# The seventh of eight batches: its 29 key and value pieces dealt differently over the 19 steps, its context loads and turns a step later

**Profiler page.** How to read it: one execution, slowest core, us unless ns; L and a number is a source line. 1 busy time by engine, 2 the same in 40 slices (tenths; PEclk the granted TensorE clock), 3 DMA queues, 4 the chain that set the end, 5 groups by cost and what they waited for, 6 DMA issues and landing times.

```text
span 1268.5 us, 19957 instructions
## 1 busy us (share of the span) xinstructions
PE 1208.1 (95%) x6397; PEld 1039.4 (82%) x6398; DVE 919.0 (72%) x1333; ACT 740.3 (58%) x1164; POOL 468.9 (37%) x335
## 2 busy tenths in 40 slices
PE   6889999999999999999999989988999899999997
PEld 5778888898898898898898779777877788887886
DVE  4567787777777777777777757775889844688885
ACT  4556666666666566566666645654325445687781
POOL 3325555445445445545535541564432300000002
PEclk9999999999999999999999999999999999999999
DMA  8247667667757667657657762925277446699983
GB/s 191 64 125 211 170 173 217 180 166 201 193 167 202 182 169 212 179 163 217 186 158 201 201 159 56 221 51 100 67 299 241 169 153 218 201 337 348 361 311 108
DMA packets 268787, 238.74 MB, mean 188 GB/s; under 512 B 74880, under 2 KB 215584, under 8 KB 268720
## 3 DMA queue, kind: packets, MB, share of 16 engines
q1 hardware_dynamic: 266112, 232.84, 64.2%
q0 software_dynamic: 1280, 4.20, 1.0%
q10 hardware_dynamic: 1344, 1.05, 0.3%
HBM read 170.42 MB, written 67.60 MB: 188 GB/s over the span
## 4 chain that ended last, share of the span: by engine, by line
PE 60%; DVE 10%; issue 10%; POOL 7%; DMA 5%; ACT 4%; SPq 2%; DVEq 0%; ACTq 0%; POOLq 0%
PE ps_turn L167 7%; PE ps_turn L169 7%; PE ps_turn L168 7%; POOL PTb L573 5%; PE ps_out L1101 3%; PE ps_scores L1089 3%; PE ps_out L2453 3%; PE ps_out L2455 3%; PE ps_out L2454 3%; PE ps_scores L2429 3%; PE ps_scores L2427 3%; POOL cT_lo L557 3%; PE ps_scores L2428 3%; PE ps_scores L167 2%; PE ps_scores L169 2%
## 5 line engine op out<-in xcount | busy, mean ns | idle before, releaser
L573 POOL TENSOR_TENSOR PTb<-PTr,PTb 128x896 fp32r<-128x896 f32 (+1 forms) x112 | 222.1, 1983 | 334.1 <-ACT PTb L726 334.1
L717 ACT ACTIVATE ps_scores<-ps_scores,stat 128x896 f32<-128x896 f32 (+1 forms) x112 | 101.0, 902 | 174.1 <-DVE stat L904 173.9
L767 DVE SCALAR_TENSOR_TENSOR Ks<-ps_turn,bkc,Ks 64x384 fp32r<-64x384 f32 (+2 forms) x224 | 141.8, 633 | 63.3 <-ACT Ks L611 58.4
L169 PE MATMUL ps_turn<-cT_hi,Wkv_lo 128*128 128x384 f32 (+2 forms) x448 | 153.6, 343 | 0.0
L167 PE MATMUL ps_turn<-cT_hi,Wkv_hi 128*128 128x384 f32 (+2 forms) x448 | 153.5, 343 | 0.0
L168 PE MATMUL ps_turn<-cT_lo,Wkv_hi 128*128 128x384 f32 (+2 forms) x448 | 153.4, 342 | 0.0
L557 POOL TENSOR_TENSOR cT_lo<-cT_raw,cT_hi 128x384 fp32r<-128x384 f32 (+2 forms) x124 | 127.0, 1045 | 65.2 <-ACT cT_hi L601 64.8
L917 DVE STREAM_TRANSPOSE Tt<-ps_scores 128x896 f32<-128x896 f32 (+1 forms) x112 | 115.8, 1034 | 46.8 <-ACT ps_scores L717 30.2
L167 PE MATMUL ps_turn<-Wkv_hi,cT_hi 128*128 128x512 f32 (+1 forms) x364 | 142.9, 392 | 0.5 <-DVE Ks L767 0.5
L169 PE MATMUL ps_turn<-Wkv_hi,cT_lo 128*128 128x512 f32 (+1 forms) x364 | 142.9, 393 | 0.0
L168 PE MATMUL ps_turn<-Wkv_lo,cT_hi 128*128 128x512 f32 (+1 forms) x364 | 142.9, 393 | 0.0
(11 more groups left out here) (425 smaller groups left out, 2694.7 us busy)
## 6 DMA issues: line engine op xcount, KB each, us to landing
wu_raw<-in_L_ffn_W_dram SPq DMA_DIRECT2D x64, 1024.0 KB, 6.5
p_groups<-Tt SPq DMA_DIRECT2D x224, 112.0 KB, 3.0
PTr<-p_groups SPq DMA_DIRECT2D x56, 448.0 KB, 3.5
p_groups<-Tt SPq DMA_DIRECT2D x224, 96.0 KB, 2.8
PTr<-p_groups SPq DMA_DIRECT2D x56, 384.0 KB, 3.5
raw<-in_ctx_dram SPq DMA_DIRECT2D x64, 192.0 KB, 3.5
raw<-in_ctx_dram SPq DMA_DIRECT2D x30, 256.0 KB, 4.7
raw<-in_ctx_dram SPq DMA_DIRECT2D x32, 160.0 KB
```

Source lines behind the costliest of these rows:

```text
L169: last = nc.tensor.matmul(out_ap, sl, mh, start=False, stop=(i == len(pairs) - 1))
L573: nc.gpsimd.tensor_tensor(PTb[m % 2][:, 1, :, 0:cols], PTr[m % 2][:, :, 0:cols], f32(PTb[m % 2][:, 0, :, 0:cols]), ALU.subtract).then_inc( ...
L767: ins = nc.vector.scalar_tensor_tensor(out=Ks[c][64:128, j, o:o + wide], in0=acc[64 * h:64 * h + 64, 0:wide], scalar=bkc[:, j:j + 1], in1= ...
```

**Old kernel.**

| | before |
|---|---|
| median of 3 runs (lowest to highest) | 1271.82 us (1269.88 to 1272.77) |
| the profiled execution: its time, its span | 1270.32 us, 1268.5 us |
| TensorE busy in the span | 1208.1 us (95%) |
| VectorE, ScalarE, GpSimd busy | 919.0, 740.3, 468.9 us (72, 58, 37%) |
| share of the chain that ended last: TensorE, VectorE, GpSimd, DMA, ScalarE | 60, 10, 7, 5, 4% |
| granted clock, mean | 0.995 |

**Computes.**

```python
q = (x @ Wq + bq).reshape(B, N, H, hd).transpose(0, 2, 1, 3)
kv = (ctx @ Wkv + bkv).reshape(B, K, 2, H, hd).transpose(2, 0, 3, 1, 4)
k, v = (kv[0], kv[1])
attn = jnp.einsum('bhnd,bhkd->bhnk', q * SCALE, k)
attn = jax.nn.softmax(attn, axis=-1)
out = jnp.einsum('bhnk,bhkd->bhnd', attn, v)
...
x = x + _L0_xattn_ref(_layernorm(x, axis=-1), ctx_1024, ...)
```

**Change tried.** Only batch 6 differs. The pieces of its steps go from 1, 1, 2, 2, 2, 2, 2, 2 and 1, 1, 2, 1, 1, 2, 1, 1, 2, 1, 2 to 1, 1, 2, 1, 1, 2, 1, 2 and 1, 2, 2, 2, 2, 2, 2, 1, 1, 2, 1: 11 in place of 14 in the first eight steps, 14 in place of 10 in the eight steps after them, 4 in place of 5 in the last three. The three pieces that leave the first half make values of the second chunk; they are first read in step 11. Eight of the batch's sixteen context blocks are turned one step later, and the loads behind them are issued one step later.

```diff
--- before.py
+++ after.py
@@ -53,9 +53,9 @@
     LAG = 3
     PAIRS = 2 * NP
     SLOTS_BATCH = {False: (1, 1, 2, 2, 2, 2, 2, 2) + (1, 1, 2, 2, 2, 2, 2, 3),
-                   True: (1, 1, 2, 2, 2, 2, 2, 2) + (1, 1, 2, 1, 1, 2, 1, 1, 2, 1, 2)}
+                   True: (1, 1, 2, 1, 1, 2, 1, 2) + (1, 2, 2, 2, 2, 2, 2, 1, 1, 2, 1)}
     BLOCK_STEPS = {False: ((1, 1, 2, 2, 5, 5, 6, 6), (1, 1, 2, 2, 5, 5, 6, 6)),
-                   True: ((1, 1, 2, 2, 5, 5, 6, 6), (1, 1, 2, 2, 6, 6, 7, 7))}
+                   True: ((1, 1, 2, 2, 6, 6, 7, 7), (2, 2, 3, 3, 6, 6, 7, 7))}
     SETTLED = 2
     TURNS_UNIT = 2 * NP
     TURNS_FIRST = KC
@@ -323,8 +323,9 @@
 
         for last in (False, True):
             slots = SLOTS_BATCH[last]
-            assert len(slots) == PAIRS + LAG * last and sum(slots) == KV_BATCH and sum(slots[:NP]) == PIECES[1]
-            assert sum(slots[:LAG]) <= KC and sum(slots[NP:NP + LAG]) <= KC
+            assert len(slots) == PAIRS + LAG * last and sum(slots) == KV_BATCH 
+            assert PIECES[1] - SUBS[1][1][1] <= sum(slots[:NP]) <= PIECES[1] <= sum(slots[:NP + LAG - 1])
+            assert sum(slots[:LAG]) <= KC and sum(slots[:NP + LAG]) <= PIECES[1] + KC
 
         def blocks_at(g, last):
 
@@ -486,19 +487,22 @@
                             load_blocks(sp, b + 1, 0, 0, (0, 1))
                         elif g == 3:
                             load_blocks(sp, b + 1, 0, 0, (2, 3))
-                        elif g == 6:
+                        elif g == 6 + last:
                             sp.wait_ge(sem("ctx_turned"), ctx_before(b, 1))
                             load_blocks(sp, b + 1, 0, 1, (0, 1))
-                        elif g == 7:
+                        elif g == 7 + last:
                             load_blocks(sp, b + 1, 0, 1, (2, 3))
                         elif g == NP + 2:
 
                             sp.wait_ge(sem("o_summed"), n0 + NP + 1)
-                            load_blocks(sp, b + 1, 1, 0, (0, 1))
+                            if not last:
+                                load_blocks(sp, b + 1, 1, 0, (0, 1))
                             store_outputs(sp, b, 0, False)
                         elif g == NP + 3:
-                            load_blocks(sp, b + 1, 1, 0, (2, 3))
+                            load_blocks(sp, b + 1, 1, 0, (0, 1) if last else (2, 3))
                         elif g == NP + 4:
+                            if last:
+                                load_blocks(sp, b + 1, 1, 0, (2, 3))
                             sp.wait_ge(sem("s_made"), n0 + NP + 4)
                             load_query_part(sp, b + 1, 0, 0)
                         elif g == NP + 5:
```

**Estimate beforehand.** TensorE's work was taken to bound two-piece steps, the probabilities' way through DRAM one-piece steps. Last scores 8.6 + 2.1 - 6 - 3 = 1.7 us later, then 4.7 us less: about 3 us less, 1269.0 us, between 1264.5 and 1273.5.

**Effect.** Run time stayed within half a per cent, up by 0.42%.

The changed kernel takes 1275.36 us (median of 7 runs, 1270.87 to 1276.74) where the kernel before took 1269.88 us (1267.28 to 1272.77) beside it. The ratio is 1.0042, with an interval of 1.0028 to 1.0055: it is slower by 0.4%, about 5.5 us. The profiled execution has a span of 1273.2 us (1268.5 before). TensorE is busy for 1207.9 us in it (1208.1 before): the work is the same, the waits are not.

A forecast was written before the change was run, and what follows sets the result against it.

The forecast's parts named there:

- the SyncE cadence: First eight steps of batch 6: stores and loads back through DRAM set about 5.5 us a step, 44 us for eight.
- the lag: First eight steps: products run three steps behind the scores, which was to take some 3 us off the 44 us.
- The fill in the second half: Steps 9 to 14, two pieces each: roughly 3 us of the moved work was to fill time idle before.
- The end of the batch: Behind the last scores: one piece less (2.1 us), most of the idle stretch and slow clock (2.2 + 1.3 us), 4.7 us less.
- The other side: First-half one-piece steps wait 6.2 us each, idle time moves there, thinner tail waits longer: near 1274.5 us; slower had chance 0.2.

**Why the prediction was wrong.**

**What was predicted.** The forecast was 1269.0 us, 3 us faster, as the sum of three terms: the first eight steps 6 us shorter, because three value pieces (8.6 us of TensorE's work) leave them; steps 8 to 14 longer by four pieces, 10.7 us, less 3 us of old idle time; and the end of the batch 4.7 us shorter. Measured were 1275.36 us against 1269.88 us, and in the traces +0.65, +9.86 and -5.64 us. The measured time lies above the range of 1264.5 to 1273.5 us, and the change was a loss, not a gain.

**The main cause of the outcome.** Work was moved from steps in which TensorE isn't what holds the pace to steps in which it is. The first eight steps are held by the way of the probabilities through DRAM and the copies behind it: scores, maximum, exponential, transpose, four stores, their landing, the load, the split, the product. With three of its pieces thinned to a quarter, 5.8 us of TensorE's work less, the kernel before took 1269.22 us against 1269.38 us, and the eight steps took 46.87 us in place of 47.03 us. So taking pieces out of them gains nothing, while in steps 8 to 14 every moved piece adds its 2.1 to 2.7 us. Two value pieces moved would have been paid for by the shorter end of the batch; with one of the three put back the kernel took 1269.50 us, the same as before. So the third, with the wait for keys that its leaving opens, makes the loss.

**The step that failed: eight steps at 5.5 us of the SyncE cadence need 44 us, less some 3 us for the lag, so the first half gets 6 us shorter.** It got 0.65 us longer. The loop through DRAM was named and its size was wrong. The 5.5 us was a mean of two intervals between stores from the second half, 6.2 and 4.9 us. In the first half the stores of the kernel before start 5.95 us apart over seven steps (661.18 to 702.82 us), which is 47.6 us for eight, by the trace that was at hand. That pace alone doesn't prove a floor, since stores and steps keep the same pace whatever holds them; that it was one, the kernel with three thinned pieces shows. The 3 us off for the lag had no basis either: the lead that the lag gives was there before the change too, as steps 0 to 2 took 13.8 us in both kernels. After the change the stores start 5.80 us apart, so three pieces less shortened the loop by 1.0 us in seven steps, and a new wait of 1.95 us in front of step 8 (told below) took that back. The eight steps were bound by both sides at once: TensorE was busy for 45.5 of 47.0 us, and with one store of four the kernel before took 45.52 us for them; a near full engine was taken for the one that sets the time. A smaller slip: matmuls of a value piece start 0.23 us apart, so the three pieces are 8.2 us, not 8.6.

The Trainium skill, "DMA: Bandwidth & Descriptors", section "Latency and other measured facts", gives an HBM access as 0.2 us on average and 2 us at high load, and says that this round trip is the dominant part of a transfer's fixed cost. The traces agree as far as they show it, in that bytes don't set the landing: with one store in place of four the load of step 3 still followed 4.5 us after the end of the stores' issue, against 4.0 us with four, both beside context loads, at a DMA share of 0.90 to 0.93 and of 0.98. No run here separates the access itself from the rest of the 4 us.

**A step left out: the wait for keys.** With 11 pieces in the first half, the last piece of keys stands in step 7, and the scores of step 8 read it. They waited 1.95 us for ScalarE and VectorE to copy it, and the clock granted in the 6 us around and behind was 0.72. With one value piece put back between the two the kernel took 1269.50 us, the same as before (0.9997, 0.9987 to 1.0007). In the trace the piece costs the first half 1.1 us, not 2.7, and the second half gets 4.4 us back. Moving this one piece accounts for the whole measured loss by the medians, and for 3.3 of the 4.9 us by the two traces; the trace with the piece put back is of an execution 4.8 us above its median, and how the rest is made up isn't settled. The run removes the wait and takes 2.7 us of work out of the second half together; which share each has by the medians is not shown.

**The fill in the second half: 3 us expected, 1.3 us there.** The idle time of steps 8 to 14 before was 0.27 and 1.00 us. Work of 10.2 us was added (three value pieces and one key piece), less 1.3 us filled, plus 1.6 us for the slower clock of step 8: 10.5 us against the 9.86 us measured, with 0.6 us unaccounted for.

**The end of the batch: 4.7 us expected, 5.6 us measured.** This term held: a key piece of 2.1 us less, 1.7 us less of idle time (1.6 against 3.3 us), and the clock at 1.00 where before the last values ran at 0.78. The clock's share isn't firm: with the old deal and one store of four in the first half, the end of the batch had 3.4 us of idle time, a clock of 1.00 all the same, and took 22.08 us, 1.6 us less than the 23.68 us of the kernel before.

**The other side.** The strongest way to a slower kernel was named as 1274.5 us: one-piece steps wait, the idle time moves there, and the thinner end of the batch waits longer. The first two happened; the third didn't, as the end became 5.6 us shorter. Stores 5.95 us apart in the first half were a reason to give this case more than a chance of 0.2.

**What it was not.** With the context loads and turns left where they were, and only the deal changed, the kernel took 1274.52 us, so these are innocent. The slow clock is no main cause either. Behind step 8 of the changed kernel it cost 1.6 us in the trace: 5.85 us from the scores of step 8 to those of step 9, against 4.24 us before, with one piece of the same size in each case. But in an execution of the kernel in which only the deal was changed the clock there was 1.00, steps 8 to 14 took 44.31 in place of 45.90 us, and the kernel was as slow (1274.52 us). With matmuls without use in the idle stretches the clock there was 1.00 too, and the kernel took 1275.40 us; those matmuls lengthened the first half by 1.5 us themselves.

**What stays open.** With three quarters of the stores left out in the first half, the eight steps took 45.18 us in the changed kernel, 2.5 us less, where 4 to 7 us was expected of a pure store-and-load cadence. The trace of that run shows what took over: three of the first seven loads then waited for the product with V of two steps earlier, where none did in the changed kernel; once SyncE waited 3.6 us for the sum `U` (0.9 us in the changed kernel); and the scores of step 8 still waited 1.84 us for keys. So behind the stores stands a second limit, the order of the copies, the maximum and the sum on VectorE. How much each part would give was not tried apart.

**What to carry to other kernels.**

An engine that is busy 97% of a stretch need not set its time. Before moving work out of it, look in that stretch, and not in its neighbour, for what its idle time waits for, and thin its work there as a trial: if the stretch keeps its length, another loop is the floor. The pace of a queue alone doesn't tell, as all parts of a loop keep one pace. Work moved out of a stretch at such a floor gains nothing there and costs its full length where it lands. And see what stands directly in front of a consumer: work that isn't read there, between the last producer and its reader, is time that the copies need anyway.

**What the runs showed of the hardware.**

An idle stretch of TensorE of 2.54 us (step 3 of the changed kernel) went with a granted clock of 0.86 and 0.85 over twelve microseconds around and behind it. One of 2.96 us at the same place, in an execution of the kernel in which only the deal of the pieces was changed, went with 1.00 (same columns as above: length; busy us and instructions of PE, PEld, DVE, ACT, POOL; granted clock, DMA share, GB/s):

```profile
673.00:679.00 6.00, 3.04 (x18) 2.45 (x17) 4.30 (x7) 3.90 (x8) 3.68 (x4) 1.00 0.73 197
679.00:685.00 6.00, 6.00 (x32) 5.12 (x31) 4.49 (x7) 1.99 (x4) 1.84 (x1) 1.00 1.01 248
```

In front of step 8 the same two executions idled 1.95 and 1.82 us, and the clock over 703 to 709 us was 0.72 and 1.00. So in these runs the length of the idle stretch doesn't tell whether the clock falls behind it, and the matmuls at the slower clock in one trace aren't a fixed part of a kernel's time.
